# A graph network with experts on one core: when rows of the experts are gathered, and when x is loaded

### What is the reference?

```python
x = x + gnn(layernorm(x), edge_index, W1, b1, W2, b2, W3, b3, Wfc, bfc)
x = x + ffn(layernorm(x)[None], gate_w, gate_b, w1, b1, w2, b2)[0]

def gcn_conv(x, W, b, row, col, norm, n):        # norm = dinv[row] * dinv[col], dinv = 1/sqrt(degree)
    h = x @ W
    return segment_sum(h[col] * norm[:, None], row, n) + b
# gnn: relu(conv), relu(conv), relu(conv), then h @ Wfc + bfc

def ffn(x):                                       # C = 489 rows for each of E = 8 experts
    idx, prb = top1(softmax(x @ gate_w + gate_b))
    pos = place of the row among the rows of its expert; kept = pos < C
    buf[idx, pos] = x
    hmid = relu(einsum('ecd,edf->ecf', buf, w1) + b1)
    ybuf = einsum('ecf,efd->ecd', hmid, w2) + b2
    return nan_to_num(ybuf[idx, pos] * (prb * kept))
```

### Which lines change?

It has four parts. (1) The fetch of an expert's rows is cut into its four parts; each is issued right behind the scatter of the same part two experts back, and the fetches of experts 0 and 1 are issued at the start. (2) The first two pieces of x (tiles 0 to 7) are loaded by the sync engine's queue during the count matrix, before its third tile, into a place of their own, `x_first`; the third piece is loaded by the same queue once the degrees' columns have landed. Before, all of them were issued by ScalarE's queue after the last window of the count matrix. (3) One filling product fewer stands behind the transposition of the degrees. (4) In the third convolution the first two tiles of x for the residual are loaded ahead of the head's weights, not behind them.

```diff
-BUSY_BEFORE_ROOTS = (14, 9)
+BUSY_BEFORE_ROOTS = (14, 8)
...
+        t["x_first"] = t["work"][:, 14336 - CUTS[2] * P:14336].rearrange("p (t f) -> p t f", t=CUTS[2])
...
             for d in range(NT):
+                if d == 2:
+                    sp.wait_ge(t["pads_out"], 16)
+                    for i, (a, b) in enumerate(zip(CUTS, CUTS[1:NPIECE])):
+                        sp.dma_start(t["x_first"][:, a:b, :], io["x"][a * P:b * P, 0:P]
+                                     .rearrange("(t p) f -> p t f", p=P)).then_inc(h_landed[i], 16)
...
             sp.dma_start(deg_cols[0:NT, :], deg_dram.rearrange("(t p) -> t p", p=P)).then_inc(edges_in, 16)
+            sp.wait_ge(win_ready, RING + NW)
+            sp.wait_ge(edges_in, 144)
+            a = CUTS[NPIECE - 1]
+            sp.dma_start(h_in[:, a:NT - 1, :], io["x"][a * P:(NT - 1) * P, 0:P]
+                         .rearrange("(t p) f -> p t f", p=P)).then_inc(h_landed[NPIECE - 1], 16)
+            sp.wait_ge(pads_set, 6)
+            sp.dma_start(h_in[0:LAST, NT - 1, :], io["x"][(NT - 1) * P:N, 0:P]).then_inc(h_landed[NPIECE - 1], 16)
...
-            act.wait_ge(win_ready, RING + NW)
-            for i, (a, b) in enumerate(zip(CUTS, CUTS[1:])):
-                full = min(b, NT - 1)
-                act.dma_start(h_in[:, a:full, :], io["x"][a * P:full * P, 0:P]
-                              .rearrange("(t p) f -> p t f", p=P)).then_inc(h_landed[i], 16)
-            act.wait_ge(pads_set, 6)
-            act.dma_start(h_in[0:LAST, NT - 1, :], io["x"][(NT - 1) * P:N, 0:P]).then_inc(h_landed[NPIECE - 1], 16)
...
+        def source(n, i):
+
+            a, b = CUTS[i], CUTS[i + 1]
+            if n == 0 and i < NPIECE - 1:
+                return x_first[:, a:b, :]
+            return h_first if n in first[1:3] and i == 0 else h_in[:, a:b, :]
...
+                    if layer == 2 and g == 0:
+                        sp.dma_start(x2[:, 0:LT, :], io["x"][0:LT * P, :]
+                                     .rearrange("(t p) d -> p t d", p=P)).then_inc(group_landed[1], 16)
...
-                    if layer == 2 and 1 <= g <= NG:
+                    if layer == 2 and 2 <= g <= NG:
...
-            def fetch(e):
-
-                if e >= 2:
-                    pool.wait_ge(out_rows_set, ST * (e - 1))
-                for s in range(ST):
-                    m = slot_rows(s)
-                    pool.indirect_dma_start(
-                        out=slot_rows_in[0:m, e % 2, s, :], out_offset=None, in_=rows_dram[:, :],
...
+            def fetch(e, s):
+                m = slot_rows(s)
+                pool.indirect_dma_start(
+                    out=slot_rows_in[0:m, e % 2, s, :], out_offset=None, in_=rows_dram[:, :],
...
-            fetch(0)
+            for e in range(2):
+                for s in range(ST):
+                    fetch(e, s)
             pool.wait_ge(t["x_shown"], 16 * (NG + (LT > 1 and NT % LT == 0)))
             for e in range(NE):
-                if e + 1 < NE:
-                    fetch(e + 1)
                 for s in range(ST):
                     m = slot_rows(s)
                     pool.wait_ge(out_rows_set, ST * e + s + 1)
...
                     ).then_inc(out_rows_out, 16)
+                    if e + 2 < NE:
+                        fetch(e + 2, s)
```

More of the change, by code:

```diff
@@ L650, in convolutions @@
         h_first = work[:, 12736:12736 + CUTS[1] * P].rearrange("p (t f) -> p t f", t=CUTS[1])
+        x_first = t["x_first"]
+        def source(n, i):
[3 more added lines that the diff above has]
+            return h_first if n in first[1:3] and i == 0 else h_in[:, a:b, :]
         assert 9600 + N <= 12736 and 12736 + CUTS[1] * P <= 13312
@@ L797, in _ @@
                         load_aggregates(g)
-                    if layer == 2 and 1 <= g <= NG:
+                    if layer == 2 and g == 0:
+                        sp.dma_start(x2[:, 0:LT, :], io["x"][0:LT * P, :]
+                                     .rearrange("(t p) d -> p t d", p=P)).then_inc(group_landed[1], 16)
+                    if layer == 2 and g == 0:
+                        sp.dma_start(wfc, io["L0_gnn_Wfc"].rearrange("(k p) n -> p k n", p=P)).then_inc(heads_landed, 16)
+                        sp.dma_start(bfc, io["L0_gnn_bfc"].rearrange("(o n) -> o n", o=1)
+                                     .to_broadcast([P, D])).then_inc(heads_landed, 16)
+                        sp.dma_start(gate_w, io["L0_ffn_gate_w"].rearrange("(k p) e -> p k e", p=P)).then_inc(heads_landed, 16)
+                        sp.dma_start(gate_b, io["L0_ffn_gate_b"].rearrange("(o e) -> o e", o=1)
+                                     .to_broadcast([P, NE])).then_inc(heads_landed, 16)
+                    if layer == 2 and 2 <= g <= NG:
                         if g == NG:
@@ L808, in _ @@
                                          .rearrange("(t p) d -> p t d", p=P)).then_inc(group_landed[g % 3], 16)
[L809 to L815, removed]
                     if layer == 2 and 3 <= g < 5:
@@ L926, in _ @@
                             for tile in range(a, b):
-                                last = dve.tensor_scalar(h_in[:, tile, :], h_in[:, tile, :], mean_var[:, tile, 0:1],
+                                row = source(n, i)[:, tile - a, :]
+                                last = dve.tensor_scalar(row, row, mean_var[:, tile, 0:1],
                                                          rstd[:, tile:tile + 1], ALU.subtract, ALU.mult)
@@ L930, in _ @@
                         dve.wait_ge(hi_set, NPIECE * n + i + 1)
-                        h = h_first if layer and j == 0 and i == 0 else h_in[:, a:b, :]
+                        h = source(n, i)
                         dve.scalar_tensor_tensor(out=parts[n % 2][:, 1, a:b, :], in0=h,
@@ L1382, in _ @@
             pool.memset(slot_rows_in, 0.0).then_inc(rows_blank, 1)
-            def fetch(e):
-                if e >= 2:
-                    pool.wait_ge(out_rows_set, ST * (e - 1))
-                for s in range(ST):
-                    m = slot_rows(s)
-                    pool.indirect_dma_start(
-                        out=slot_rows_in[0:m, e % 2, s, :], out_offset=None, in_=rows_dram[:, :],
-                        in_offset=bass.IndirectOffsetOnAxis(ap=slot_token[0:m, e * ST + s:e * ST + s + 1], axis=0),
-                        bounds_check=N - 1, oob_is_err=False,
-                    ).then_inc(rows_in[e % 2], 16)
+            def fetch(e, s):
+                m = slot_rows(s)
+                pool.indirect_dma_start(
+                    out=slot_rows_in[0:m, e % 2, s, :], out_offset=None, in_=rows_dram[:, :],
+                    in_offset=bass.IndirectOffsetOnAxis(ap=slot_token[0:m, e * ST + s:e * ST + s + 1], axis=0),
+                    bounds_check=N - 1, oob_is_err=False,
+                ).then_inc(rows_in[e % 2], 16)
             pool.wait_ge(rows_blank, 1)
             pool.wait_ge(slots_set, 1)
-            fetch(0)
+            for e in range(2):
+                for s in range(ST):
+                    fetch(e, s)
             pool.wait_ge(t["x_shown"], 16 * (NG + (LT > 1 and NT % LT == 0)))
             for e in range(NE):
-                if e + 1 < NE:
-                    fetch(e + 1)
                 for s in range(ST):
```

### What did one profiled run look like?

How to read it: one execution, slowest core, us unless ns; L and a number is a source line. 1 busy time by engine, 2 the same in 40 slices (tenths; PEclk the granted TensorE clock), 3 DMA queues, 4 the chain that set the end, 5 groups by cost and what they waited for, 6 DMA issues and landing times. The chain is left out here.

```text
span 1493.6 us, 23748 instructions
## 1 busy us (share of the span) xinstructions
PE 1372.6 (92%) x7302; PEld 839.4 (56%) x7303; DVE 683.8 (46%) x1895; ACT 495.1 (33%) x888; POOL 201.0 (13%) x231
## 2 busy tenths in 40 slices
PE   3887777769999999999999999999999997799998
PEld 1232222235555655555558755555557886798987
DVE  7999888855002611010104411010105777577775
ACT  3347999941002411010104311010103333155462
POOL 2000000000001200000014200000004332334342
PEclk9999999989999999999999999999999999799999
DMA  0113444441113722010317431110318442145451
GB/s 19 36 51 80 100 100 100 100 98 43 49 47 103 208 91 74 13 43 0 111 39 208 123 118 41 46 43 0 105 40 271 135 132 88 58 133 169 135 167 48
DMA packets 131615, 133.10 MB, mean 89 GB/s; under 512 B 11797, under 2 KB 123538, under 8 KB 130395
## 3 DMA queue, kind: packets, MB, share of 16 engines
q1 hardware_dynamic: 123989, 121.29, 27.5%
q0 software_dynamic: 4096, 8.56, 1.8%
q10 hardware_dynamic: 3462, 2.39, 0.7%
HBM read 69.07 MB, written 46.58 MB: 77 GB/s over the span
## 5 line engine op out<-in xcount | busy, mean ns | idle before, releaser
L1187 PE MATMUL banks<-AT,work 128*128 (+2 forms) x2254 | 430.5, 352 | 0.0
L1187 PEld LDWEIGHTS banks<-AT,work 128*128 (+1 forms) x2254 | 219.0, 97 | 210.3
L579 PE MATMUL win_ps<-work 128*128 128x391 f16 x776 | 191.5, 346 | 62.4 <-DVE work L424 32.0
L889 DVE TENSOR_SCALAR work<-banks,scale 128x446 f32<-128x446 f32 x30 | 20.5, 682 | 467.7 <-PE banks L1193 345.4
L1204 PE MATMUL banks<-AT,work 128*128 128x446 f16 (+1 forms) x1050 | 199.0, 352 | 0.0
L1009 ACT ACTIVATE work<-banks,scale 128x447 f32<-128x447 f32 (+1 forms) x40 | 25.3, 633 | 512.9 <-PE banks L1193 360.7
L424 DVE TENSOR_SCALAR work<-work 128x391 f16<-128x391 f16 x676 | 185.1, 323 | 0.1
L579 PEld LDWEIGHTS win_ps<-work 128*128 128x128 f16 x776 | 69.6, 115 | 157.6 <-DVE work L424 72.5
L1204 PEld LDWEIGHTS banks<-AT,work 128*128 128x128 f16 x1050 | 102.0, 97 | 96.5
L862 POOL TENSOR_TENSOR agg_lo<-work,agg_hi 128x512 fp32r<-128x512 f32 (+3 forms) x75 | 81.0, 1082 | 538.1 <-ACT agg_hi L1026 538.1
L541 ACT ACTIVATE work<-win_ps 128x391 f16<-128x391 f32 x200 | 100.5, 502 | 81.7 <-PE win_ps L579 81.7
(11 more groups left out here) (232 smaller groups left out, 1685.1 us busy)
## 6 DMA issues: line engine op xcount, KB each, us to landing
AT<-work SPq DMA_DIRECT2D x200, 97.8 KB, 3.4
AT<-in_L_ffn_w SPq DMA_DIRECT2D x16, 1024.0 KB, 5.7
h_dram<-work SPq DMA_DIRECT2D x48, 256.0 KB, 2.6
work<-agg_dram SPq DMA_DIRECT2D x24, 512.0 KB, 4.3
agg_dram<-work SPq DMA_DIRECT2D x40, 223.0 KB, 2.7
work<-h_dram SPq DMA_DIRECT2D x8, 1088.0 KB
agg_dram<-work SPq DMA_DIRECT2D x30, 223.5 KB, 3.1
rows_dram<-AT SPq DMA_DIRECT2D x24, 256.0 KB
```

The costliest lines, as they stand in the source:

```text
L579: return pe.matmul(win_ps[:, q % WBUF, 0:SC], dst_hot, src_hot[:, 0:SC], start=first, stop=last, skip_group_check=True)
L1187: pe.matmul(banks[:, c, 0:CS[c + 1] - CS[c]], parts[n % 2][:, part, bass.ds(d, 1), :].rearrange("p a f -> p (a f)"), AT[:, bass.ds(d, 1), ...
```

### What were the times without the change?

| what | value |
|---|---|
| time, median of 3 runs | 1494.42 us (1493.97 to 1495.18) |
| profiled execution: own time | 1495.36 us |
| profiled execution: span | 1493.6 us |
| TensorE busy | 1372.6 us, 92% of the span |
| VectorE busy | 683.8 us, 46% |
| ScalarE busy | 495.1 us, 33% |
| GpSimd busy | 201.0 us, 13% |

### What was predicted before the run?

TensorE was taken to bound the kernel, counting its idle stretches and those where all engines wait. Terms 5.7 + 0.9 + 4.1 = 10.7 us and slightly more gave 1483.3 us, in 8 of 10 cases 1479.5 to 1488.0.

### Did it help?

New time over old: 0.9922, so faster.

The changed kernel takes 1483.82 us (median of 4 runs, 1480.73 to 1484.29) against 1494.8 us before (median of 4, 1493.97 to 1495.65). The ratio is 0.9922 with a 95% interval of 0.9906 to 0.9938: 0.8% faster, 11.0 us between the medians. The profiled execution took 1483.73 us, its span is 1482.0 us; before, the span was 1493.6 us; unrounded, the two traces differ by 11.7 us.

A forecast was written before the change was run, and what follows sets the result against it.

The forecast's parts named there:

- The degrees' way through memory: Between count matrix and first convolution: degrees' load issued at about 326.1, not 329.98; TensorE's transposition at 327.7 instead of 331.58.
- The filling products: Behind the degrees' transposition: eight products instead of nine on a slowed engine, at 0.30 us each, 2.4 us in all.
- The last piece of x: First convolution: the last megabyte is first needed some 5 us after normalisation starts and has about 8 us; no wait.
- The third convolution: Third convolution: x no longer queues behind the head's weights, so the first relu stops holding up TensorE: 0.9 us.
- The experts: Expert stage: rows fetched two experts back are there some 20 us early, so four transpositions' waits go: 4.1 us.
- The rival the prediction named: Loads of x delay count-matrix stores, late x starves first convolution: some 14 us together, 1498 us; slower by over 0.2%: 0.02.

### Why was the prediction right?

The main cause: the store of the degrees no longer shares the DMA engines with a burst of x. In the profiled executions this shortened the stretch from the last window of the count matrix to the first normalisation from 16.94 to 9.28 us, 7.66 of the 11.7 us gained. With only the loads of x put back that stretch took 16.12 us, and the kernel 1488.45 us and not 1483.82.

**The total.** The prediction added 5.7 us for this stretch, 0.9 us for the third convolution, 4.1 us for the experts and a little more, and so came to 1483.3 us. What it said of the causes was right except for how early the gathered rows would be. That the total came within 0.5 us is in part luck: between the two traces the stretch gained 2.0 us more than forecast, the third convolution 1.3 us more (through a clock that the change did not touch), the experts 0.4 us less, and 1.9 us were lost in three stretches that the sum put at nothing.

**The degrees' way through memory.** The prediction said that the load of the degrees, issued 6.8 us after their store because 1.6 MB of x went out meanwhile, would be issued when a store that takes 2.6 us has landed. The way was right and the gain too small: it is issued after 1.38 us. The 2.6 us were the median of stores of 256 KB; this one has 12.2 KB. With only the third piece of x (two thirds of it) put back at its old place the gap was 5.57 us; with all of x behind the degrees and none of it early, 1.37 us. The gap thus hangs on whether a large transfer is in flight, and between these two sizes much less on its size (each figure is of one trace; with 1.6 MB in flight three traces had 6.36, 6.41 and 6.76 us). Being on another queue did not protect the store: x was issued by ScalarE's queue, the degrees by the sync engine's. The Trainium skill ("DMA: Bandwidth & Descriptors", Issuing engines are not separate DMA queues) says that transfers from several issuing engines run on the same 16 DMA engines and interleave; the trace agrees, with 6.76 us for 12.2 KB beside 1.6 MB from another queue, and 1.38 us alone.

**The filling products.** The filling products behind the degrees' transposition serve only to keep TensorE busy. The prediction held that without the long pause in front of them they no longer run slowly, and counted eight of them at the 0.30 us each of the first filling: 2.4 us. Right in kind: the granted clock was 0.50 of full speed in them before and 1.00 after, and nine took 4.21 us, then eight 2.05 us. At 0.26 us each they were faster than counted, as the first filling had run at a mean clock of 0.79. With the loads of x as before but TensorE filled through most of the wait (a pause of 0.93 us was left of 4.62), the clock did not fall and the eight took 2.05 us, too, where they took 3.78 us after the pause. By these rates the product left out is worth 0.3 to 0.5 us. The sum for the stretch, 5.7 us against a measured 7.66, was 2 us too small, 1.5 us of it in the store (5.4 us shorter and not 3.9) and the rest in the filling and the way to it. The end of the count matrix, which the prediction held fixed, came 0.76 us later in this trace.

**The last piece of x.** Two thirds of x are now loaded only behind the degrees. Predicted: no wait for them. Right. VectorE goes from the second piece to the third at about 334.7 us without a wait, 7.8 us after its load was issued.

**The third convolution.** With x loaded ahead of the head's weights the first relu should no longer come late. The prediction said 0.9 us; that wait of TensorE is gone, and the traces show 2.2 us for the tail of this convolution (the part with the head). Most of that is not the change. In the first 8 us of this tail the granted clock was 0.83 and 0.74 of full speed before, and 1.00 after. Among seven traces in which x is loaded ahead of the head's weights, four have 1.00 there and take 143.4 or 143.5 us for the tail, and three have it between 0.74 and 0.83 there and take 145.0 or 145.1 us. Before, at 0.83 and 0.74, it was 145.6 us. So at the same clock the new order is worth 0.5 to 0.6 us; beside the 0.9 us gained, the wait for the head's operand grew from 0.5 to 1.2 us. The other 1.6 us is a clock that falls in some executions and not in others. No run put the old order back alone, so these 0.5 to 0.6 us rest on the comparison of traces.

**The experts.** The prediction said that the rows would be there some 20 us early, so that all 4.1 us of waits go. The sum held, as the waits fell to 0.4 us and the stage became 3.7 us shorter; the reason did not. Two experts back is counted from the scatter, which comes late in an expert's turn: the last part of the fetch for expert e+2 is issued 3.6 us after the last product of expert e, and its rows are transposed after the first products of expert e+1, some 7.4 us on. Before, it was issued 8.2 us after, behind a scatter and three other fetches. This last part was brought forward by 4.6 us, not by 20. And 3.8 us of that were spent at once: the last part now goes out 2 us behind the 1 MB of w1 and lands in 7.3 us, where it took 3.6 us. With w1 cut to 16 rows (the rest of it left out) the last part landed in 3.4 to 3.5 us and no transposition waited. So the rows come just in time and not early. Of six traces with the new fetch the changed kernel's is the one that shows waits of TensorE in this stage for gathered rows, and its 190.8 us is the longest; one has 0.9 us of such waits before its weight loads and takes 190.2 us; four have 189.5 or 189.6 us, three of them with the whole of w1, where the last part landed in at most 6.8 us. Against the 194.5 us of before that is 5.0 us, the 4.1 us of waits and slower transpositions behind them. With only the fetches put back the stage took 193.8 us and the kernel 1488.16 us.

**What fell short of a proof.** The rival the prediction named (loads of x hold up the row stores of the count matrix) has no sign in the rows: the next tile load of the count matrix behind the early loads goes out at 102.23 us, and at 102.19 us before. The end of the count matrix differs by up to 3.1 us among traces (318.21 to 321.30 us) whichever way x is loaded: 318.69 to 321.30 us in the four traces with the early loads, 318.21 to 321.06 us in the four without. A cost of the early loads below some 1 us is thus not excluded. In three traces a step of over 1 us comes before the sixth tile load, well behind the early loads, one of the three having no early load at all (x as before, TensorE kept busy). What causes it stays open. With the clock in the third convolution (1.6 us) and in the gate's stretch (30.9 us at a granted clock of 0.92 in its second half in one trace, 33.1 to 33.6 us at 0.75 or 0.76 in the seven others), it is why the kernels' times agree with what the changed stretches give to 2 or 3 us only.

### What carries over to other kernels?

A small transfer on the critical path that goes out beside a large one can pay for the large one, even if another engine issues it (here 6.76 us and not 1.38, and 7.3 us and not 3.6): put the large one behind it, and only then ask whether it must be early at all (here the kernel took 1483.09 us with nothing early and 1483.82 us with a third of x early). What follows a pause of TensorE is to be priced at the clock granted after it, and a wait taken away gives that back as well (eight filling products: 3.78 us after a pause of 4.62 us, 2.05 us after one of 0.93 us). A trace that differs in its clock where nothing was changed must have that taken out before a term is credited. A fetch hung behind an event is as early as that event: count from the last product of the step it hangs on, and see what else that step sends out at the same moment.

### What was not expected of the hardware?

- Taking a third of x out of the burst (1.6 MB to 1.1 MB in flight) shortened the time from the 12.2 KB store to the load that waits for it from 6.4 us to 5.6 us only; with none in flight it was 1.4 us.
- The granted clock after one and the same wait of 1.9 us, at the start of the third convolution's tail, stayed at 1.00 in four traces and fell to between 0.74 and 0.83 in four (the kernel before among them), with 1.6 us between the lengths of the tail.
- A gather of up to 105 rows of 2 KB took 2.1 to 3.5 us to land with w1 cut to 16 rows, and up to 7.3 us when it went out 2 us behind 1 MB from the sync engine's queue. In the three traces in which it took at most 6.8 us behind 1 MB, TensorE waited for no rows.
